# Weight preparation spread through attention, barriers replaced by single waits, a compiler option dropped

### Which function is being tuned?

```python
def quantize(w):
    gamma = mean(abs(w))
    return clip(round(w / (gamma + 1e-8)), -1, 1)
xn = layernorm(x)                                   # x: 2048 x 2048 on each core
q, k = rope(xn @ wq.T + bq), rope(xn @ wk.T + bk)   # 32 heads of 64
v = xn @ wv.T + bv
s = causal_attention(q, k, v) @ wo.T + bo
hidden = sigmoid(xn @ quantize(w1).T) * (xn @ quantize(w2).T)   # w1, w2: 5632 x 2048
g = silu(hidden @ quantize(w3).T)                   # w3: 2048 x 5632
out = x + s * g
```

### What was edited?

The helper emit_tail places any kind of weight job in order; 8 jobs follow every 15 attention tasks, 3 every output tile of the output projection, and 4 every chunk of the first FFN half. The gamma loads move from SP's to ACT's stream. The barriers after attention and after the output projection give way to waits on the engines and transfers concerned, and FFN loads wait for the repacks of w1 and w2, or for those of w3. The patch that passed a weight-load option to the compiler is gone.

```diff
-    _bu.run_command = _run_command_ldw      # had replaced --enable-ldw-opt=false by =true
...
-            tl = P.dma("sy", gch[b][:, 0:cw], src, waits=[t_gred[b]])
+            tl = P.dma("sq", gch[b][:, 0:cw], src, waits=[t_gred[b]])
...
+            if w3_i == len(w3jobs):
+                t_w3T_all[0] = P.qtok("sw")
...
+    def emit_tail(k):
+        left = k
+        while left > 0:
+            if gj_i < len(gamma_jobs):
+                emit_gamma_some(min(left, len(gamma_jobs) - gj_i))
+                left = 0
+            elif not p2_done[0]:
+                emit_p2()
+                p2_done[0] = True
+            elif qj_i < len(quant_jobs):
+                n0 = qj_i
+                emit_quant_some(left)
+                left -= qj_i - n0
+            elif rp_i < len(repack_jobs):
+                n0 = rp_i
+                emit_repack_some(left)
+                left -= rp_i - n0
+            elif w3_i < len(w3jobs):
+                n0 = w3_i
+                emit_w3_some(left)
+                left -= w3_i - n0
+            else:
+                return
...
-        if job_tick % 30 == 0:
-            if qj_i < len(quant_jobs):
-                emit_quant_some(4)
-            elif rp_i < len(repack_jobs):
-                emit_repack_some(4)
-            else:
-                emit_w3_some(7)
-    emit_quant_some(10 ** 9)
-    emit_repack_some(10 ** 9)
-    emit_w3_some(10 ** 9)
-    t_ffnw = P.qtok("sw")
-
-    P.barrier()
+        if job_tick % 15 == 0:
+            emit_tail(8)
+    t_p4_pe = P.tok("pe")
+    t_p4_act = P.tok("act")
+    t_p4_dve = P.tok("dve")
...
-                waits=[t_woT_free[wb], t_cast["wo"]], transpose=True))
+                waits=[t_woT_free[wb], t_cast["wo"], t_p4_pe], transpose=True))
...
+            emit_tail(3)
...
-    P.barrier()
+    t_p5_pe = P.tok("pe")
+    t_p5_dve = P.tok("dve")
+    while qj_i < len(quant_jobs) or rp_i < len(repack_jobs):
+        emit_tail(8)
...
-                            waits=t_xnt_w))
+                            waits=t_xnt_w + [t_p5_pe]
...
-                        waits=[t_w12_free[b1], t_ffnw, t_w3b_free[0],
+                        waits=[t_w12_free[b1], t_rp_done[0], t_rp_done[1],
+                               t_p4_pe, t_p4_dve, t_w3b_free[0],
...
+            emit_tail(4)
+        while w3_i < len(w3jobs):
+            emit_tail(8)
...
-                                waits=[t_w3b_free[h], t_ffnw, t_hid_done,
+                                waits=[t_w3b_free[h], t_w3T_all[0], t_hid_done,
```

More of the change, by code:

```diff
@@ L5 @@
 import concourse.mybir as mybir
-import concourse.bass_utils as _bu
 from concourse.bass_utils import run_bass_kernel_spmd
[L9 to L18, removed]
-    _bu.run_command = _run_command_ldw
-    _bu._ldw_patched = True
 F32 = mybir.dt.float32
@@ L455, in emit_quant_some @@
             qj_i += 1
+    p2_done = [False]
     t_wXT_free = [None, None]
@@ L654, in build_nc @@
     t_rp3_free = None
-    t_w3T_done = None
+    t_w3T_all = [None]
     def emit_w3_some(k):
         nonlocal w3_i, t_w3ch_free, t_w3q_done, t_w3a_free, t_w3c_free
-        nonlocal t_rp3_free, t_w3T_done
+        nonlocal t_rp3_free
         for _ in range(k):
@@ L717, in emit_repack_some @@
             t_rpb_free = tw
-            t_rp_done[mi] = tw
+            if rp_i + 1 >= len(repack_jobs) or repack_jobs[rp_i + 1][2] != mi:
+                t_rp_done[mi] = P.qtok("sw")
             rp_i += 1
+    def emit_tail(k):
[6 more added lines that the diff above has]
+                emit_p2()
+                p2_done[0] = True
+            elif qj_i < len(quant_jobs):
[12 more added lines that the diff above has]
+                return
     t_qt = [None, None]
@@ L841, in build_nc @@
         job_tick += 1
-        if job_tick % 30 == 0:
-            if qj_i < len(quant_jobs):
-                emit_quant_some(4)
-            elif rp_i < len(repack_jobs):
-                emit_repack_some(4)
-            else:
-                emit_w3_some(7)
-    emit_quant_some(10 ** 9)
-    emit_repack_some(10 ** 9)
-    emit_w3_some(10 ** 9)
-    t_ffnw = P.qtok("sw")
-    P.barrier()
+        if job_tick % 15 == 0:
[3 more added lines that the diff above has]
+    t_p4_dve = P.tok("dve")
+    t_dbgc = None
     if dbg:
-        P.dma("sy", ctx_dbg.ap(), CTX[:, :])
+        t_dbgc = P.dma("sy", ctx_dbg.ap(), CTX[:, :], waits=[t_ctx_done])
     es4p.close()
@@ L880, in build_nc @@
                         b_in["bo"].ap()[0:1, oc * 512:(oc + 1) * 512],
-                        waits=[t_bsl5])
+                        waits=[t_bsl5, t_p4_pe])
         t_last = None
@@ L885, in build_nc @@
             ps = ps5[pb5]
-            w = tws + [t_ps5_free[pb5], t_ctx_done]
+            w = tws + [t_ps5_free[pb5], t_ctx_done, t_p4_act]
             for dt in range(DT):
@@ L923, in build_nc @@
                             xnT_sc.ap()[dt * 128:(dt + 1) * 128, :],
-                            waits=t_xnt_w))
+                            waits=t_xnt_w + [t_p5_pe]
+                            + ([t_dbgc] if dbg else [])))
     sgb = RC.take("sgb", [128, 256], BF16)
@@ L942, in build_nc @@
     t_sgf6_free = None
-    t_hid_free = None
+    t_hid_free = t_s_done + [t_p5_dve]
     t_wlast = None
@@ L963, in build_nc @@
             tl1 = P.dma("sy", w12b[b1][:, :], in1,
-                        waits=[t_w12_free[b1], t_ffnw, t_w3b_free[0],
+                        waits=[t_w12_free[b1], t_rp_done[0], t_rp_done[1],
+                               t_p4_pe, t_p4_dve, t_w3b_free[0],
                                t_w3b_free[1]])
             tl2 = P.dma("sy", w12b[b2][:, :], in2,
-                        waits=[t_w12_free[b2], t_ffnw, t_w3b_free[0],
+                        waits=[t_w12_free[b2], t_rp_done[0], t_rp_done[1],
+                               t_p4_pe, t_p4_dve, t_w3b_free[0],
                                t_w3b_free[1]])
@@ L984, in build_nc @@
                             start=(dtt == 0), stop=(dtt == DT - 1)))(pa, dt, b1, htl, lo),
-                            waits=(([tl1, t_p61_free[lsp]] + t_xnt2)
+                            waits=(([tl1, t_p61_free[lsp], t_p5_dve,
+                                     t_p4_act] + t_xnt2)
                                    if dt == 0 else []),
@@ L995, in build_nc @@
                             start=(dtt == 0), stop=(dtt == DT - 1)))(pc, dt, b2, htl, lo),
-                            waits=([tl2, t_p62_free[lsp]] if dt == 0 else []),
+                            waits=([tl2, t_p62_free[lsp], t_p5_dve,
+                                    t_p4_act] if dt == 0 else []),
                             n=(1 if dt == DT - 1 else 0))
@@ L1064, in build_nc @@
                                                ob * 256:(ob + 1) * 256],
-                                     waits=[t_xob_free[xb_]])
+                                     waits=[t_xob_free[xb_], t_p4_pe])
                         t_sl = P.dma("sw", sob[xb_][:, :],
@@ L1068, in build_nc @@
                                                ob * 256:(ob + 1) * 256],
-                                     waits=[t_sob_free[xb_], t_s_done])
+                                     waits=[t_sob_free[xb_], t_s_done,
+                                            t_p4_pe])
                         if pend_ost[0] is not None:
```

### What does the profiler show before the change?

How to read it: one execution, slowest core, us unless ns; L and a number is a source line. 1 busy time by engine, 2 the same in 40 slices (tenths; PEclk the granted TensorE clock), 3 DMA queues, 4 the chain that set the end, 5 groups by cost and what they waited for, 6 DMA issues and landing times.

```text
span 8865.5 us, 51893 instructions; the slowest of 8 cores (8769.5 to 8865.5 us)
## 1 busy us (share of the span) xinstructions
PE 4328.7 (49%) x15760; PEld 1505.9 (17%) x15760; DVE 2564.4 (29%) x3595; ACT 1370.3 (15%) x1656; POOL 840.3 (9%) x1364
## 2 busy tenths in 40 slices
PE   0011136445545555556555000000098997789977
PEld 0000012112210000000000000000033443334433
DVE  0255545443234444444444001220011211112211
ACT  0000001221013333333333001110000110011100
POOL 0000014442000000000000001110000000100011
PEclk9855568777765555555555555555598998899988
DMA  9755543343221111111111774334423222322233
GB/s 111 143 164 171 172 135 89 102 105 90 69 70 38 33 38 37 45 37 38 38 40 42 173 174 128 107 109 120 124 56 106 67 76 85 100 82 76 72 101 98
DMA packets 734801, 811.40 MB, mean 92 GB/s; under 512 B 504256, under 2 KB 574272, under 8 KB 731456
## 3 DMA queue, kind: packets, MB, share of 16 engines
q1 hardware_dynamic: 633152, 438.91, 18.6%
q0 software_dynamic: 92160, 360.79, 15.5%
q10 hardware_dynamic: 9216, 8.39, 0.3%
HBM read 533.23 MB, written 222.30 MB: 85 GB/s over the span
## 4 chain that ended last, share of the span: by engine, by line
PE 40%; DMA 27%; DVE 18%; issue 6%; SPq 4%; ACT 3%; another core or an unknown queue 1%; POOL 1%; DVEq 0%; POOLq 0%; ACTq 0%
PE p L1041 7%; PE p L980 7%; PE p L991 7%; PE psc L806 6%; DMA gch<-w 6%; PE psS L766 5%; DVE rcs L812 5%; DMA w3ch<-w 4%; SPq L112 3%; PE pqkv L498 3%; PE ps L888 3%; DMA w1q<-q2c 3%; DVE q2c L447 2%; DMA rpb<-w3q 2%; DVE gacc L277 2%
## 5 line engine op out<-in xcount | busy, mean ns | idle before, releaser
L888 PE MATMUL ps<-woT,CTX 128*128 128x512 bf16 x1024 | 245.4, 395 | 1566.1 <-DMA woT<-wo_bf 1566.1
L774 ACT ACTIVATE expb<-psS,negm 128x1024 bf16<-128x1024 f32 x640 | 708.9, 1113 | 1217.9 <-PE psS L766 1217.9
L498 PE MATMUL pqkv<-wXT,XNT 128*128 128x512 bf16 x3072 | 756.6, 403 | 209.6 <-DMA wXT<-wq_bf 193.2
L806 PE MATMUL psc<-expb,VBUF 128*65 128x512 bf16 x1280 | 675.4, 630 | 261.2 <-DVE expb L784 161.0
L1041 PE MATMUL p<-w3b,HIDT 128*128 128x512 bf16 x2816 | 634.1, 390 | 205.8 <-DMA w3b<-w3qT 205.8
L980 PE MATMUL p<-XNT,w12b 128*128 128x512 bf16 x2816 | 659.2, 389 | 59.4 <-issue 36.3
L766 PE MATMUL psS<-qtb,ktb 64*128 64x512 bf16 x1280 | 659.1, 617 | 17.4 <-DMA ktb<-k_sc 17.4
L991 PE MATMUL p<-XNT,w12b 128*128 128x512 bf16 x2816 | 656.0, 387 | 0.8 <-DMA w12b<-w2qT 0.7
L335 PE MATMUL pstr<-id_sb,xcb 128*128 128x128 bf16 x256 | 29.8, 309 | 998.7 <-DVE xcb L322 998.7
L812 DVE RECIPROCAL rcs<-psc 1x512 bf16<-1x512 f32 x128 | 429.4, 3355 | 275.6 <-PE psc L806 274.6
L277 DVE TENSOR_REDUCE gacc<-gch 128x1 f32<-128x1024 f32 (+1 forms) x272 | 321.4, 1187 | 429.4 <-DMA gch<-w 429.2
(11 more groups left out here) (107 smaller groups left out, 2975.2 us busy)
## 6 DMA issues: line engine op xcount, KB each, us to landing
gch<-w SPq DMA_DIRECT2D x256, 512.0 KB, 4.4
dch<-w POOLq DMA_DIRECT2D x176, 512.0 KB, 4.7
w3ch<-w POOLq DMA_DIRECT2D x64, 704.0 KB, 5.5
w3b<-w3qT SPq DMA_DIRECT2D x16, 2816.0 KB, 16.7
w1q<-q2c POOLq DMA_DIRECT2D x88, 256.0 KB, 2.4
w2q<-q2c POOLq DMA_DIRECT2D x88, 256.0 KB, 2.4
w1qT<-rpb POOLq DMA_DIRECT2D x16, 1408.0 KB, 7.8
w2qT<-rpb POOLq DMA_DIRECT2D x16, 1408.0 KB, 7.8
```

Source lines behind the costliest of these rows:

```text
L498: P.emit("pe", (lambda pp, dtt, ltt, wbb: lambda e: e.matmul(pp[:, :], XNT[:, dtt * L + ltt * 128:dtt * L + ltt * 128 + 128], wXT[wbb][:, ...
L774: t_exp = P.emit("act", (lambda ps_, ex_, gl, nn: lambda e: e.activation(ex_[:, 0:gl * 512], ps_[:, 0:gl * 512], AF.Exp, bias=negm[:, nn:n ...
L806: t_cm = P.emit("pe", (lambda vs, ex_, jj, st, sp: lambda e: e.matmul(psc[:, :], vs, ex_[:, jj * 512:(jj + 1) * 512], start=st, stop=sp))( ...
L888: P.emit("pe", (lambda pp, dtt, ltt, wbb: lambda e: e.matmul(pp[:, :], CTX[:, dtt * L + ltt * 128:dtt * L + ltt * 128 + 128], woT[wbb][:, ...
```

### How fast was the old version?

| | before |
|---|---|
| time, median of 2 runs | 8981.87 us (8937.93 to 9025.8) |
| profiled execution, its own time | 8867.02 us |
| its span (slowest core, core 5) | 8865.5 us |
| spans of the eight cores | 8769.5 to 8865.5 us |
| PE busy | 4328.7 us (49%) |
| DVE busy | 2564.4 us (29%) |
| ACT busy | 1370.3 us (15%) |
| POOL busy | 840.3 us (9%) |
| PE, weight loads | 1505.9 us (17%) |
| chain that ended last | PE 40%, DMA 27%, DVE 18%, issue 6% |

### What happened to the run time?

Faster: a run takes 5.8% less time than it did.

| | before | after |
|---|---|---|
| time, median | 8937.93 us (9 runs, 8813.55 to 9025.8) | 8417.33 us (12 runs, 8296.98 to 8663.69) |
| ratio | 1 | 0.9421, 95% interval 0.9353 to 0.9489 |
| profiled execution, its own time | 8867.02 us | 8402.61 us |
| span of core 7 in the profiled execution | 8817.5 us | 8296.6 us |
| TensorE waits between attention and output projection | 1574.86 us | 21.96 us |

The change made the kernel 5.8% faster, about 520 us; the forecast time was 8,300 us, with gains that add up to 665.

A forecast was written before the change was run, and what follows sets the result against it. It took TensorE's standstill behind attention as the costliest stretch; 8,982 less 495 (tail), 140 (first stretch) and 30 (barriers, FFN load) gave about 8,315, predicted as 8,300 us, range 7,980 to 8,620.

The forecast's parts named there:

- The tail moves into attention, and about two thirds of it stays there: Behind attention: weight jobs of some 1,535 us, during which TensorE stands still, move into attention; about 495 us won.
- the three terms: In attention: costs staying from moved jobs, about 590 us for w3 quantizations, 350 for repacks, 100 for w3 repacks.
- The quantizations of w1 and w2 keep their total: In attention: these quantizations cost about 5.2 us each and keep their total, leaving an estimated 2.9 us a task.
- The waits arise because jobs stand in batches in engines that work in order: In attention: w3 quantizations put in-order waits on ScalarE and VectorE, stopping exponentials; about 590 of 650 us stays.
- Repacks hold the Q and K loads and then w3's loads: In attention: the next head pair's Q and K loads, then w3's, queue behind repacks; 350 of 520 us stays.
- The first stretch gives 140 us: Before attention: absolute-sum loads on ScalarE's queue let Q weight transposes go early, winning 140 of TensorE's 193 us wait.
- Dropped barriers and an early FFN weight load give 30 us: Dropped barriers and an earlier first FFN weight load together give about 30 us.
- The compiler option, the strongest way to a slower time: On TensorE: if the dropped option hides weight loads, some 1,000 us is added, about 9,300 us; thought to do little.

### Why was the prediction right, and where a term was off?

The forecast was 8,300 us: 8,982 us, the median of the two runs known then, less gains of 665, rounded. The kernel before and the changed one measured 8937.93 and 8417.33 us, ratio 0.9421, a gain of about 520. So the gain was put 145 us too high, and the time came nearer, 117 us off, by luck: a base that was 44 us too high made up for a part. The main cause is that the weight jobs no longer run alone behind attention: with the old placement put back and all else of the change kept, the kernel took 1.0005 of the time before (0.9958 to 1.0052), and with the new placement alone in the old kernel it took 0.9523 (0.9426 to 0.962).

- **The tail moves into attention, and about two thirds of it stays there: right.** I forecast 495 us won from a tail of some 1,535 (its three stretches as I gave them, 536, 654 and 365, add up to 1,555): 590 us of waits for w3's quantization, 350 for repacks and 100 for w3's repacks would come onto attention. Measured on core 7, TensorE's gap behind attention fell from 1,574.86 to 21.96 us and attention grew from 2,255 to 3,312 us, 495 us won. Reckoned at the 3.1 us a task that attention takes without jobs, the three terms came to 544, 335 and 88 us. That the sum is 495 to the microsecond is luck, as the next point shows.
- **The quantizations of w1 and w2 keep their total: off.** I took their cost as unchanged, 5.2 us each. They cost 271 us in attention before, about 3.2 us each in batches of four, and 362 us after, 4.2 each in batches of eight: 91 us more. Charging them too much before also made a task of attention look like 2.9 us and not 3.1. The 91 us were made up by the three terms above, 73 us too high together, and by a tail that was 18 us longer than I had it.
- **The waits arise because jobs stand in batches in engines that work in order: right.** Within a batch of eight w3 quantizations ScalarE stops at each load, and exponentials placed behind stop with it: 625.9 us of waits for these loads after the change, and 525.6 us of VectorE's. With the same jobs placed one at a time, two in every five tasks, the kernel took 0.8492 of the time before, and attention 2,493 us, 819 us less than with the batches; by estimate some 120 of these come from the lower rate of jobs, six in 15 tasks and not eight. The Trainium skill, TensorE: Matmul & The Clock Gate, in its section Architectural detail: the array is 16× 32×32, not 1× 128×128, says that ScalarE's and VectorE's queues are strictly first in, first out; the trace agrees, with those 625.9 us.
- **Repacks hold the Q and K loads and then w3's loads: right.** With the Q and K loads issued ahead of the repacks, TensorE's waits for K (324.9 us) left its list, but ScalarE's longest wait for a w3 load grew from 156.5 to 339.1 us, and the ratio was 0.9328 (0.9299 to 0.9357), about 1% below that of the change itself (0.9353 to 0.9489). So the serial chain of 32 repacks, 16.3 us each through one buffer, is the price, not the place of one load; a second buffer was not tried.
- **The first stretch gives 140 us: wrong, it gave 20.** This is the term that made the forecast time too low. I counted TensorE's 193 us wait for Q weights as mostly to be won by moving the absolute-sum loads to ScalarE's queue. The wait did vanish, but the loads' waits for reductions moved with them into ScalarE's stream. ScalarE then waited 767.5 us for reductions before it could evict projections, TensorE waited 92.3 us for ScalarE, 55.0 us for the bias of Q and 30 us more for the normalized input, and the reductions' own wait for loads rose from 411.6 to 458.2 us. Attention began at 2577.3 us instead of 2597.7; in three other runs with these loads on ScalarE's queue it began between 2,563 and 2,619, so even the 20 us are within the spread. The Trainium skill, DMA: Bandwidth & Descriptors, section Issuing engines are not separate DMA queues, says that spreading the issue over engines saves only the issuing engine's time; the trace agrees, for a gamma load lands in 4.5 us from ScalarE's queue against 4.4 from SyncE's.
- **Dropped barriers and an early FFN weight load give 30 us: wrong, they gave 3 at most.** TensorE's wait at the start of the FFN went from 37.3 to 34.3 us, and with the new placement alone, barriers kept, it was 33.3. The first FFN weight load stands in SyncE's stream behind 16 loads of the normalized input, and those wait for the output projection's last matmul.
- **The compiler option, the strongest way to a slower time, shows no effect.** I feared some 1,000 us if it is what hides weight loads. Sixteen FFN matmuls of 512 columns take 3.45 us before and after, and without the option but with the old placement the kernel took 1.0005 of the time before. The option was not run alone, and no run shows whether it changed the compiled program.

### What carries over to other kernels?

When background jobs are placed in an engine's instruction stream, place them one at a time and far enough apart that each job's load lands before the engine comes to it: the same 226 jobs cost attention about 1,330 us in batches of eight and about 510 us one by one, a small part of the difference being the lower rate. A wait that vanishes is no gain by itself; look at which engine's stream now holds the waiting instruction, and what is queued behind it. If a serial chain of transfers through one buffer is longer than the work beside it, moving its victims out of the way hands the wait to the next one.

### What did the runs show of the hardware that was not expected?

- A ScalarE that stood 767.5 us at waits of transfers that it had to issue moved the end of the projections by only 20 us, and that to the earlier side: the traces suggest that VectorE's chain of 272 reductions and their loads, the last of them at 1,364 us before and at 1,386 after, bounds the stretch up to there, whichever queue issues them; this was not run by itself.
- With a weight load of about 100 ns before every matmul, matmuls of 512 columns still follow each other at 3.45 / 16 = 0.216 us in the FFN, with and without the option: the loads are hidden.
- TensorE's granted clock was 0.50 (1.2 GHz) in every stretch of attention, also where jobs stand one by one and TensorE is busy for 1,333 of 2,493 us.
